# A graph layer's edge loop and its tables: tables built between the feature tiles, k and v gathered once a group, another order of SyncE, 128-row gathers

## The edit

The first two phases become one: x is loaded first, each engine's instructions for the tables (`lists`, `build_codes`, `tables`) stand between those of the tiles, the loops are written out, and the plain transfers of the tables move to GpSimd's queue. The row numbers for the gathers stay in the core's memory (`c.source`); only the codes go through code_tab. GpSimd gathers once for each of the 391 groups into one of six buffers, waits by `done_row` until a buffer's steps are done, and counts landed groups in `kv_landed`; the other engines read the buffer's number from a packed word. SyncE's body has a new order. The spare tile of acc and q is gone. The gathers from xt_tab and al_tab take 128 rows in place of 124.

```diff
-SHIFT_G, SHIFT_W = 9, 6
+SHIFT_G, SHIFT_W, SHIFT_U = 9, 6, 3
...
-NTE = NT + 1
...
-def schedule_phase(nc, T):
+def front_phase(nc, T):
...
+            for k in range(LOADS):
+                rows = T.x[k * PER * R:(k + 1) * PER * R, :].rearrange("(t p) f -> p t f", p=R)
+                for share in (slice(0, EVEN), slice(EVEN, R)):
+                    sp.dma_start(X[share, k * PER:(k + 1) * PER, :], rows[share]).then_inc(c.x_in[k], 16)
+            sp.wait_ge(tail_set, 1)
+            sp.dma_start(X[0:TAIL, NT - 1, :], T.x[(NT - 1) * R:N, :]).then_inc(c.x_in[LOADS], 16)
...
+            def store_kv(t):
+                sp.wait_ge(kv_ready, t + 1)
+                sp.dma_start(T.kv_tab[t * R:t * R + EVEN, :], kv[0:EVEN, t % 2, :]).then_inc(kv_out[t % 2], 16)
+                sp.dma_start(T.kv_tab[t * R + EVEN:(t + 1) * R, :], kv[EVEN:R, t % 2, :]).then_inc(kv_out[t % 2], 16)
+            for t in range(NT):
+                sp.wait_ge(h_ready, t + 1)
+                sp.dma_start(T.h_tab[t * R:t * R + EVEN, :], hs[0:EVEN, t % 2, :]).then_inc(h_out[t % 2], 16)
+                sp.dma_start(T.h_tab[t * R + EVEN:(t + 1) * R, :], hs[EVEN:R, t % 2, :]).then_inc(h_out[t % 2], 16)
+                if t >= 2:
+                    store_kv(t - 2)
+            store_kv(NT - 2)
+            store_kv(NT - 1)
...
+            pool.wait_ge(pads_set, 3)
+            pool.dma_start(before_i[1:P, 0:1], T.dst[0:(P - 1) * P].rearrange("(p f) -> p f", f=P)[:, P - 1:P],
+                           allow_slow_non_contiguous=True).then_inc(before_in, 16)
...
+            clear(pool, 0)
+            clear(pool, 1)
+            pool.wait_ge(meta_built, 2 * NCH)
+            pool.dma_start(T.code_tab[:, :], by_group[:, :, :].rearrange("p a b -> p (a b)")).then_inc(meta_out, 16)
+            pool.wait_ge(meta_out, 16)
+            pool.dma_start(last[:, :, :].rearrange("p a b -> p (a b)"), T.code_tab[P - 1:P, :].broadcast_to([NT, NG * G])).then_inc(last_in, 16)
...
+            pool.wait_ge(h_ready, NT)
+            nc.gpsimd.memset(c.acc[:, LOADS * PER * F:NT * H * W], 0.0).then_inc(acc_clear, 1)
...
+            def lists(n):
+                if n == 0:
+                    v.wait_ge(edges_in, 6 * 16)
+                    link(nc.vector.tensor_copy(dst_f[:, :, :], dst_i[:, :, :]))
+
...
+            def build_codes(k):
+                v.wait_ge(transposed, k + 1)
+                rows = slice(k * P // G, min((k + 1) * P // G, NG))
+                bank = ps[:, 6 + k % 2, 0:2 * P].rearrange("p (w a t) -> p w a t", w=2, t=G)[:, :, 0:rows.stop - rows.start]
+                nc.vector.tensor_copy(c.source[:, rows, :], bank[:, 0]).then_inc(meta_built, 1)
+                nc.vector.tensor_copy(by_group[:, rows, :], bank[:, 1]).then_inc(meta_built, 1)
+
+            def tables(n):
+                if n == 0:
+                    v.wait_ge(last_in, 16)
+                    link(nc.vector.tensor_scalar(less[:, :], last[:, :, G - 1], limit[0:NT, 0:1], None, ALU.is_lt))
+                    link(nc.vector.tensor_reduce(turn[0:NT, :], less[:, :], AX, ALU.add))
+
...
+                if n == 2:
+                    v.wait_ge(nt_counted, 1)
+                    link(nc.vector.scalar_tensor_tensor(done_f[:, :], iota[0:1, 0:NG], 1.0, ps[0:1, 7, 0:NG], ALU.add, ALU.add))
+                    link(nc.vector.tensor_copy(c.done_row[0:1, :], done_f[:, :]))
...
+            for t in range(PER):
+                tile_stats(t)
+            share_norms(0)
+            share_scales(0)
+            copy_hT(0)
+            for t in range(NT):
+                if t + 1 < NT:
+                    copy_hT(t + 1)
+                v.wait_ge(kv_ps, t + 1)
+                wait(v, kv_out[t % 2], 32 * (t // 2))
+                nc.vector.tensor_copy(kv[0:R, t % 2, :], ps[0:R, 4 + t % 2, :]).then_inc(kv_ready, 1)
+
+                if t < LISTS_AT:
+                    for n in range(PER + 6 * t, min(PER + 6 * (t + 1), NT)):
+                        tile_stats(n)
+                    if t == PER - 4:
+                        share_norms(1)
+                if t == PER - 3:
+                    share_scales(1)
+                lists(t - LISTS_AT)
+                if CODES_AT <= t < CODES_AT + NCH:
+                    build_codes(t - CODES_AT)
+                tables(t - TABLES_AT)
+
+        @block.scalar
...
+                if t == CODES_AT - 1:
+                    pe.wait_ge(codes_set, 1)
+                if CODES_AT - 1 <= t < CODES_AT - 1 + NCH:
+                    transpose_codes(t - CODES_AT + 1)
+                if t == TABLES_AT + 1:
+                    pe.wait_ge(reached, 1)
+                    pe.wait_ge(meta_built, 2 * NCH)
+                    nc.tensor.matmul(ps[:, 7, 0:NG], ones[:, :], passed[:, :], start=True, stop=True)
+                    nc.tensor.matmul(ps[:, 6, 0:NS], ones[:, :], reach[:, :], start=True, stop=True).then_inc(nt_counted, 1)
...
-def feature_phase(nc, T):
...
+        def load(eng, i):
+
+            return eng.value_load(c.group_row[0:1, bass.ds(i, 1)], min_val=0, max_val=(1 << 2 * (SHIFT_G + SHIFT_U)) - 1)
+
+        def groups(eng, word):
+
+            low = (1 << SHIFT_G) - 1
+            return tuple(eng.snap(e).with_bounds(min_val=0, max_val=NG - 1) for e in (word & low, (word >> SHIFT_G) & low))
+
+        def buffers(eng, word):
+
+            low = (1 << SHIFT_U) - 1
+            return tuple(eng.snap(e).with_bounds(min_val=0, max_val=U - 1)
+                         for e in ((word >> 2 * SHIFT_G) & low, (word >> 2 * SHIFT_G + SHIFT_U) & low))
 
         def windows(eng, i):
 
...
         @block.sync
         def _(sp):
             def body(i, m, k):
                 new, old = within(i, 0, NP), within(i, 4, NP + 4)
-                if new:
-                    ea = groups(sp, i)
-                    for h in range(2):
-                        s, u = 2 * i + h, 2 * m + h
-                        wait(sp, local_ready, s - 2 * U + 1)
-                        wait(sp, prod_ready, s - 2 * U + 1)
-                        sp.sem_inc(load_begins, 1)
-                        sp.dma_start(meta[:, u, :], T.meta_tab[:, bass.ds(ea[h] * (2 * G), 2 * G)]).then_inc(meta_in[u], 16)
-                        wait(sp, hot_w_ready, s - NN + 1)
-                        sp.dma_start(nodes[:, u % NN, :], T.dst_pad[bass.ds(ea[h] * EG, EG)].partition_broadcast(P)).then_inc(nodes_in[u % NN], 16)
+
+                def store(h):
+                    s = 2 * (i - 4) + h
+                    sp.wait_ge(acc_ready, s + 1)
+                    sp.dma_start(T.part_tab[bass.ds(s * G, G), :], accF[R:P, bass.ds(window[h], 1), :].rearrange("p a f -> p (a f)")).then_inc(part_out[h], 16)
+
+                def load_code(h):
+                    s, u = 2 * i + h, (2 * m + h) % NC
+                    wait(sp, local_ready, s - NC + 1)
+                    sp.sem_inc(load_begins, 1)
+                    sp.dma_start(code[:, u, :], T.code_tab[:, bass.ds(ea[h] * G, G)]).then_inc(code_in[u], 16)
+
+                def load_nodes(h):
+                    s, u = 2 * i + h, 2 * m + h
+                    wait(sp, hot_w_ready, s - NN + 1)
+                    sp.dma_start(nodes[:, u % NN, :], T.dst_pad[bass.ds(ea[h] * EG, EG)].partition_broadcast(P)).then_inc(nodes_in[u % NN], 16)
+
+                def load_flags(h):
+                    wait(sp, peak_ready, i - NF + 1)
+                    sp.dma_start(flags[h * G * H:(h + 1) * G * H, m % NF, 0:P],
+                                 T.flag_tab[bass.ds(ea[h] * G, G), :].unsqueeze(1).broadcast_to([G, H, P])).then_inc(flags_in[m % NF], 16)
+
+
                 if old:
                     window = windows(sp, i - 4)
-                for h in range(2):
-                    if old:
-                        s = 2 * (i - 4) + h
-                        sp.wait_ge(acc_ready, s + 1)
-                        sp.dma_start(T.part_tab[bass.ds(s * G, G), :], accF[R:P, bass.ds(window[h], 1), :].rearrange("p a f -> p (a f)")).then_inc(part_out[h], 16)
-                    if new:
-                        wait(sp, peak_ready, i - NF + 1)
-                        sp.dma_start(flags[h * G * H:(h + 1) * G * H, m % NF, 0:P],
-                                     T.flag_tab[bass.ds(ea[h] * G, G), :].unsqueeze(1).broadcast_to([G, H, P])).then_inc(flags_in[m % NF], 16)
+                    store(0)
+                if new:
+                    ea = groups(sp, load(sp, i))
+                    load_code(0)
+                    load_code(1)
+                    load_nodes(0)
+                if old:
+                    store(1)
+                if new:
+                    load_flags(0)
+                    load_flags(1)
+                    load_nodes(1)
             loop(sp, NP + 4, body)
             sp.wait_ge(part_out[0], 16 * NP)
             sp.wait_ge(part_out[1], 16 * NP)
 
         @block.gpsimd
         def _(pool):
-            def body(i, m, k):
-                for h in range(2):
-                    s, u = 2 * i + h, 2 * m + h
```

(135 more changed lines are left out.)

352 lines of the change are left out of this document (131 added, 221 removed).

## The program it belongs to

```
h = relu(layernorm(x))                       # x: 6250 x 256
q, k, v = h @ Wq, h @ Wk, h @ Wv             # H = 4 heads of D = 64
e = sum(k[src] * q[dst], per head) / 16      # 200000 edges, sorted by dst
a = softmax of e over the edges of one dst
ft = segment_sum(v[src] * a, dst) + h
rst = layernorm(ft) * g + b
f = prelu(rst @ W1 + b1) @ W2 + b2           # 256 -> 1024 -> 256
x = x + layernorm(rst + f) * g + b
h = relu(layernorm(x))
xt = h @ weight                              # 256 -> 4 heads of 64
s = leaky_relu(xt[src[:n]] . attn_l + xt[dst[:n]] . attn_r)      # n = 6250
out = x + mean-like mix over heads: sum_h softmax_h(s) * xt[dst[:n]], repeated 4 times
```

## Where the time went without the edit

| | |
|---|---|
| median of 3 runs | 3451.4 us (3447.14 to 3457.93) |
| the profiled execution's own time | 3468.69 us |
| its span | 3466.9 us |
| granted TensorE clock, mean | 0.918 of full |
| PE busy | 2602.0 us (75%) |
| DVE busy | 2578.7 us (74%) |
| ACT busy | 2274.4 us (66%) |
| POOL busy | 1902.6 us (55%) |

### One profiled run, no edit

The page is one execution under the profiler, slowest core; times in us unless marked ns, Lnnn a source line. Parts: engine busy times, 40 slices in busy tenths (PEclk is TensorE's granted clock), DMA queues, the critical chain, the costliest instruction groups (busy, mean ns, idle before and its releaser), DMA issues. The chain is left out here.

```text
span 3466.9 us, 67578 instructions
## 1 busy us (share of the span) xinstructions
PE 2602.0 (75%) x11254; PEld 1972.5 (57%) x11255; DVE 2578.7 (74%) x4888; ACT 2274.4 (66%) x9423; POOL 1902.6 (55%) x1884
## 2 busy tenths in 40 slices
PE   2977777777777777777777777777777387899960
PEld 1545555555555555555555555555554266788850
DVE  7347777777777777777777777777786777788865
ACT  0337777777777777777777878777786005577740
POOL 1037767777767777767777777777673001500017
PEclk9999999999999999999999999999998558999985
DMA  6457777777777777777777777777775503511113
GB/s 154 136 164 225 228 214 218 224 217 219 218 215 218 215 216 224 216 217 222 218 220 216 220 219 229 222 214 215 206 224 126 76 26 52 104 45 44 45 27 76
DMA packets 381007, 605.35 MB, mean 175 GB/s; under 512 B 138710, under 2 KB 259412, under 8 KB 380776
## 3 DMA queue, kind: packets, MB, share of 16 engines
q0 software_dynamic: 150416, 470.42, 46.1%
q1 hardware_dynamic: 224139, 127.98, 14.9%
q10 hardware_dynamic: 6400, 6.40, 0.8%
HBM read 560.72 MB, written 43.72 MB: 174 GB/s over the span
## 5 line engine op out<-in xcount | busy, mean ns | idle before, releaser
L617 POOL DMA_INDIRECT arena<-kv_tab,arena x1768 | 1735.0, 981 | 692.0 <-issue 487.9
L711 ACT ACTIVATE arena<-arena 128x64 f32<-128x64 f32 x7072 | 1735.1, 333 | 7.2
L749 PE MATMUL psum<-arena 128*128 (+1 forms) x3536 | 968.5, 421 | 196.9 <-DVE arena L641 147.6
L749 PEld LDWEIGHTS psum<-arena 128*128 128x128 f32 x3536 | 689.1, 205 | 350.6 <-issue 250.4
L757 PE MATMUL psum<-arena 128*128 128x260 f32 x3536 | 848.0, 388 | 25.1 <-ACT arena L711 24.8
L757 PEld LDWEIGHTS psum<-arena 128*128 128x128 f32 x3536 | 657.0, 190 | 179.5 <-issue 69.1
L645 DVE TENSOR_REDUCE arena<-arena 128x16 f32<-128x1024 f32 x442 | 537.4, 1216 | 7.6
L641 DVE TENSOR_TENSOR arena<-arena,psum 128x1024 f32<-128x1024 f32 x442 | 533.6, 1207 | 11.4 <-DMA arena<-kv_tab,arena 11.4
L698 DVE SCALAR_TENSOR_TENSOR arena<-arena,psum 128x260 f32 x221 | 107.1, 485 | 531.8 <-DMA part_tab<-arena 431.8
L729 ACT ACTIVATE arena<-psum 128x32 f32<-128x32 f32 x221 | 50.3, 228 | 521.5 <-PE psum L780 521.4
L773 PE MATMUL psum<-arena 128*40 128x128 f32 x221 | 60.0, 271 | 334.7 <-DVE arena L645 334.5
(11 more groups left out here) (201 smaller groups left out, 2249.6 us busy)
## 6 DMA issues: line engine op xcount, KB each, us to landing
arena<-dst_pad SPq DMA_DIRECT2D x442, 128.0 KB
arena<-kv_tab,arena POOLq DMA_INDIRECT x1768
kv_tab<-arena SPq DMA_DIRECT2D x51, 224.0 KB
arena<-meta_tab SPq DMA_DIRECT2D x442, 4.0 KB, 2.9
arena<-flag_tab SPq DMA_DIRECT2D x442, 8.0 KB
part_tab<-arena SPq DMA_DIRECT2D x442, 4.1 KB
xt_tab<-arena SPq DMA_DIRECT2D x1, 6422.8 KB, 72.9
xt_tab<-arena SPq DMA_DIRECT2D x51, 125.9 KB
```

Source lines behind the costliest of these rows:

```text
L617: pool.indirect_dma_start(out=kv[:, u % U, g, :], out_offset=None, in_=T.kv_tab[:, :], in_offset=bass.IndirectOffsetOnAxis(ap=meta[:, u, g ...
L711: o = nc.scalar.activation(pv[:, b, g, h, 0:D], kv[:, u % U, g, F + h * D:F + (h + 1) * D], ACT.Copy, scale=pv[:, b, g, h, D:W])
L749: o = nc.tensor.matmul(qe[h][:, g, :], hot_w[:, h, g * P:(g + 1) * P], qw, start=True, stop=True)
```

## Timing with the edit

Run time went down by 4.1%.

The changed kernel takes 3314.3 us (median, 3311.2 to 3317.8) against 3454.7 us before: 0.9594 of it, 95% interval 0.957 to 0.9618. That is 140 us faster, and 214 us above the predicted 3,100 us; the stated range ended at 3,215 us.

What follows compares the result with a forecast made beforehand. With the part_tab wait gone, GpSimd's gathers would bound the loop's first 95 pairs, ScalarE and VectorE the rest. 3451 - 300 (loop) - 30 (front) - 26 (end) is about 3,095 us; predicted 3,100, between 3,010 and 3,215.

Steps and rivals of the forecast that it cites:

- The direction: Whole kernel: faster by over 0.3%, chance 0.96; within 0.3%, chance 0.01; slower by over 0.3%, chance 0.03.
- the wait that went: Edge loop: VectorE's odd accumulation waits 2.2 us a pair for part_tab; storing the even step first should remove it.
- what the loop would be left with: Edge loop: about 10 us for the first 95 pairs, 9.2 us for the other 126; 2,110 us, a gain of 300.
- The 12% fewer gathers: Edge loop: gathers fall from 1768 to 1564; nearly 8 a pair in the first half, about 6.7 in the second.
- The feared slowdown: Edge loop: waits for the previous group's landing stop GpSimd; loop 2,620 us, kernel about 3,605; slower has chance 0.03.
- The 128-row gathers: Kernel's end: 51 al_tab gathers fall from 1511 ns to the 981 ns of kv_tab's, giving back 27 us.
- The front: Ahead of the loop: tiles begin some 40 us earlier, about 13 us of transposes join TensorE's full stretch; gain 30 us.

## Looking back

### Why the prediction was wrong

**The direction, and the wait that went, were right.** The prediction took VectorE's 2.2 us wait a pair for the store into part_tab as what held the edge loop at 10.9 us, and expected the new order of SyncE to remove it. It did. With that order alone put into the kernel before, the kernel took 3333.6 us against 3454.0 us, and the wait fell from 202.7 to 4.6 us in 1000 us. With the old order put back into the changed kernel it took 3495.6 us. The early store is the main cause of the measured gain: 120 of 140 us by itself. TensorE's clock is not behind it, though its mean in the loop rose from 0.96 to 1.00: in the kernel before, the 33 pairs from 500 to 2000 us that hold a stretch of low clock take 11.0 us on average and the other 103 take 10.9 us.

**The step that failed is what the loop would be left with.** The prediction gave the first 95 pairs 10 us, by GpSimd's gathers, and the other 126 pairs 9.2 us, "where ScalarE and VectorE limit", from busy times of 8.4 to 8.6 us a pair. Measured was 10.2 us in the first part and 10.16 us in the middle, flat: a loop of 2282 us in place of 2110. (The loop before was also taken as 2,410 us and measured 2441; 221 pairs of 10.96 us are 2,422.) Busy time was taken for pace. Behind the wait that went stood another, hidden until then: the odd accumulation also needs TensorE's sums, and these stand in TensorE's program behind query products that wait for VectorE's own even multiplication. VectorE waits there 121.6 us in 1000, or 1.24 us a pair. With those sums moved ahead of the query products, the wait went and the kernel took 3248.1 us against 3314.3 us, the loop 2228 us. Even so a pair took 9.85 us, since VectorE then waited 96.2 us in 1000 for the transpose of the scores, part of it in long pairs in which TensorE had stood for ScalarE and its clock then dropped to 0.50: the 17 pairs from 500 to 2000 us with such a drop took 12.6 us on average, the other 133 took 9.6 us. No run's mean reached 9.2 us.

**The 12% fewer gathers were worth less than the argument had it.** The prediction let GpSimd pace the first half at 10.0 us a pair. Gathers set the pace only where something else was changed too. In the kernel before with the new order, GpSimd was occupied 997 of 1000 us, at 10.36 us a pair, and the loop took 2308 us. The changed kernel, with one set of gathers per group, brought it to 2282 us, 27 us less. With a quarter of the remaining gathers left out of the changed kernel, the loop fell by 46 us only, where a loop paced by gathers would have given up to 385 x 1.25 = 480 us. With TensorE's sums ahead of the query products, GpSimd was in its gathers for 482 of the 500 us from 500 us on; with both that order and a quarter of the gathers left out, the loop took 2173.4 us, 133 us less than the unchanged loop on the same chip. The feared slowdown, waits for the previous group's landing inside every group, 6.7 us a group by a price that no row stood behind, didn't come: GpSimd waited 14 us for such landings from 500 to 1500 us.

**The 128-row gathers were counted as a gain, and were a loss.** The prediction gave them 27 us at the end (26 in its sum) and didn't look at those from xt_tab in the node phase. At the end they gave 10.6 us. Most gathers there did become as short as expected, with a median of 947 ns against 1284 ns before, but some still took up to 2616 ns (2996 ns before), so their mean was 1262 ns, where 981 ns was assumed. In the node phase the same change made it 32.4 us longer (520.8 against 488.4 us), as the gathers came 1.28 us apart, kept the DMA engines busy, and one of SyncE's loads of x stood 16.3 us in issue, against 5.9 us at most before. With these gathers alone back at 124 rows, the node phase took 485.1 us, against 517.9 us with 128 rows on the same chip, and the kernel 0.951 of the time before, against 0.9594.

**The front was right in kind.** Tiles mixed with tables were to give 30 us and gave 18.6; TensorE works 50.7 us of the first 90 where it worked 24.1, but from 90 to 180 us it is busy 85.3 of 90 us where it was busy throughout.

Together: by the traces 140 us of the miss are the loop (160 gained for 300), 32 the node phase, 16 the output phase and 11 the front, 199 us in all. Most of the rest up to 214 us is that the two profiled executions lie 157.5 us apart and the medians 140, since that of the kernel before was 14 us above its median.

What stays open: the changed kernel with the old order has a loop 29 to 40 us longer than the kernel before, though it gathers 12% less. The instructions that the other engines need for the buffers' numbers, the six buffers for codes in place of twelve, or GpSimd's wait for the landing of each group (54.7 us in 1000 there) may cost this; no run tells them apart. Open is also what stops ScalarE about once in six pairs, and whether the spacing or the packets of the 128-row gathers hold up SyncE.

### What to carry to other kernels

When a wait on the critical engine goes, the gain is at most about its length less the next wait behind it, not the distance to the busy time: here 2.2 less 1.2 us a pair, and 0.8 us was measured. Follow every other operand of the instruction that waited (here TensorE's sums beside the store), place its arrival on the timeline, and take that as the new bound.

An off-path engine that is made faster should be looked at as a source of traffic: ask which transfers of the critical path share the DMA engines with its burst, and measure each place where it is made faster by itself.

### What the runs showed of the hardware

- An indirect gather costs GpSimd 0.95 us (median 949 ns) for 128 rows and 1.29 us (median 1286 ns) for 124 rows of xt_tab, with 0.3 us between two: four rows fewer cost more. It holds for rows of 16 bytes too (al_tab: 947 and 1284 ns). The 51 gathers of 128 rows of xt_tab, 1040 bytes each, moved in 2448 packets, those of 124 rows in 7344.
- A tight run of such gathers of 128 rows, 1.28 us apart, held a plain transfer of SyncE in issue for 16.3 us; gathers of 124 rows, 1.61 us apart, held it 5.1 us at most in one run and 5.9 us in another.
- Before, the mean granted clock of TensorE in the loop was 0.96, with TensorE busy 773 of 1000 us; after, 1.00 with 799 us, and with the sums first it was 0.97 with 822 us. A mean below 1.00 here is made of stretches at 0.50, the lower level (1.2 GHz), of some 3.5 us each: 23 from 1000 to 2000 us before, none after. Ahead of the one at 1485 us (before) TensorE had stood 2.02 us, ahead of the one at 1499 us (sums first) 2.92 us.
- Such stretches cost next to nothing in the kernel before (11.0 us for a pair with one, 10.9 us without) and stand in the slowest pairs with the sums first (12.6 against 9.6 us).
